# A perceiver layer on one core: the experts' work reordered by row tile, with smaller moves in the opening, the middle and the feed-forward part

## The chip, the core and the metric

The kernel runs on one core of one Trainium2 chip. The metric is the device time of one execution in microseconds (us); less is better. A core has a matrix engine (TensorE, PE in the rows, with its weight loads as PEld), VectorE (DVE), ScalarE (ACT), GpSimd (POOL) and a queue engine (SyncE, SP) that here issues transfers. Engines run their own instruction lists in order and meet only at semaphores: an instruction with a wait holds back all that stands behind it on its engine.

## What is computed

The input x has 256 rows of 512 channels, the context 25088 rows of 512 channels, all in float32.

```python
x = x + cross_attention(layernorm(x), ctx)     # 16 heads of 32, keys and values from ctx, output weights w_o
y = layernorm(x)
r = rmsnorm(y) * norm_w
u = y + conv3(r) + scan(h = tanh(a) * h + b * r)          # along the rows
x = x + u + (silu(z @ w_gate) * (z @ w_up)) @ w_down      # z = rmsnorm(u) * mlp_w, hidden 2048, biases left out here
z3 = layernorm(x)
rw = routing(z3)                               # 16 experts: softmax over those with a positive logit, else the best two
q, k, v = (sum_e rw[:, e] * (z3 @ w[e]) for w in (q_proj, k_proj, v_proj))    # 64 wide
attn = softmax(causal(q @ k.T / 8)) @ v
out = x + sum_e (rw[:, e] * attn) @ o_proj[e]
```

## The kernel before

All is one program of hand-written instruction lists, one list for each engine, with hand-set semaphores; their written order is the order on the chip. The 256 rows are two row tiles of 128 (`QT = 2`, index `t`). Products that must be accurate are done in three passes: each factor is split into a rounded "high" part (made by ScalarE, `hi_part`) and the "low" rest (made by VectorE, `lo_part`, one subtraction), and high×high, high×low and low×high are added in a PSUM bank. PSUM has eight banks of 512 floats, `ps[:, bank]`.

**Opening.** x, the weights and the first context blocks come in. `begin` makes the first block's keys and values by the list `STEPS`: K 0 to 3 and V 0 to 3, each 12 products of 128x512 in alternating banks 7 and 6 (`start_bank`). A product waits until the bank's previous result has been read, so K 2 waits for the low part of K 0 (L1227). A sample of scores gives the softmax maxima.

**Main loop.** 49 context blocks of 512 keys. For each block TensorE makes the scores (16 steps, `scores`, L635), the weighted sums (`weighted_sum`, L647) and the next block's keys and values (L605, L608), ScalarE the exponentials, VectorE their sums and low parts. The last block has no next one: TensorE goes through its 16 steps in pairs, two scores, two weighted sums, with the last four steps' denominators taken directly.

**Middle.** `finish` divides by the denominators and projects the attention output (L754) into banks 6 and 7, the four head groups `g` outside and the tiles inside. VectorE adds x (`x1`), takes the moments of both tiles (L1359, L1361), ScalarE the root (L1098, whose table of functions is loaded first), TensorE turns `y0` and `z` by transposes, ScalarE copies them, VectorE runs the scan and the convolution, adds both (L1394, `state_added`) and then `zT` (L1398) to give the input of the feed-forward part; its scaled high parts are `zz_hi`.

**Feed-forward.** 16 steps `f`. TensorE makes gate and up (24 products of 128x256), VectorE scales them (`scaled`), ScalarE applies the function, VectorE multiplies (`hT`), ScalarE takes the high part, VectorE the low part (L1429, `h_lo`); the `down` product of step f−2 (L833, six products of 128x512) follows the gate products of step f.

**Experts.** After the last `down`, VectorE makes x2, its moments and z3, TensorE turns z3 (L871), ScalarE and VectorE split it. Six projections follow (`proj_made`, L923; 24 products of 128x512 each), in the order q tile 0, q tile 1, k 0, k 1, v 0, v 1, with the routing logits (L880) after the first. VectorE makes the routing weights (L1471 to L1501; five of its operations cover all pairs of experts, 128x512), and from then on for each projection one weighing (`weighted`, L1513) and one sum (L1518). The low parts of the value weights and the output weights (L1337) lie between these. Attention of both tiles follows the last projection: scores, a causal mask by GpSimd (L562), row maxima, exponentials, transposes, `attended`, then `mixed` (L1531), its transposes, its split, and the output products (L955), 24 for each tile. The last VectorE addition (L1542) and the store end the kernel.

## Time and profile before

| | |
|---|---|
| Median of 3 runs | 2044.21 us (2042.7 to 2044.54) |
| Profiled execution, its own time | 2044.4 us |
| Its span in the trace | 2042.7 us (1.7 us lie around it) |
| TensorE busy | 1993.7 us, 98% |
| VectorE, ScalarE, GpSimd busy | 1472.2, 1073.5, 18.8 us |
| Mean granted TensorE clock | 0.992 |

Read the shares with care: the main loop is seven eighths of the span, and hides what the other stages do. The rows below therefore begin with a table by stage. Its stages are the opening (to 51.13 us), the 48 blocks of the loop (to 1836.72), the last block (to 1858.77), the middle (to 1887.69), the feed-forward part (to 1967.20) and the experts (to 2042.70).

### The profile page before, as it was taken

What the parts mean: (1) busy time and instruction counts of PE and PEld (TensorE: products, weight loads), DVE (VectorE), ACT (ScalarE), POOL (GpSimd) and SP (SyncE); (2) the same over time, 40 slices, a digit from 0 to 9 for tenths busy, and PEclk for the clock granted to TensorE, in tenths of its full rate; (3) what the DMA queues carried; (4) which work ended last, traced back from release to release, by engine and by line L of the source; (5) the groups of instructions that cost most, each with busy time, mean ns of one, the idle gap of its engine ahead of it and who ended that gap; (6) DMA issues with size and microseconds to landing.
All of it is one profiled execution on the core that took longest, in us unless ns stands there. A gap on an engine that the chain in (4) does not pass through costs nothing.

```text
span 2042.7 us, 40597 instructions
## 1 busy us (share of the span) xinstructions
PE 1993.7 (98%) x15073; PEld 1585.6 (78%) x15073; DVE 1472.2 (72%) x1572; ACT 1073.5 (53%) x1279; POOL 18.8 (1%) x23
## 2 busy tenths in 40 slices
PE   8999999999999999999999999999999999996987
PEld 6877787778777877787778777877877787774876
DVE  5777777777777777777777777777777777767676
ACT  3555555555555555555555555555555555546451
POOL 1000000000000000000000000000000000001000
PEclk9999999999999999999999999999999999998999
DMA  6444445445444454454444544544445445438220
GB/s 205 123 114 118 100 112 133 101 102 125 113 116 100 113 133 99 100 130 113 112 103 113 130 99 101 132 113 110 106 113 127 100 102 134 111 73 293 83 83 11
DMA packets 112807, 234.79 MB, mean 115 GB/s; under 512 B 20129, under 2 KB 21889, under 8 KB 106497
## 3 DMA queue, kind: packets, MB, share of 16 engines
q1 hardware_dynamic: 112770, 234.32, 46.1%
q8 instruction: 21, 0.34, 0.1%
q14 instruction: 16, 0.13, 0.0%
HBM read 77.95 MB, written 0.54 MB: 38 GB/s over the span
## 4 chain that ended last, share of the span: by engine, by line
PE 92%; DVE 5%; ACT 2%; DMA 1%; issue 1%; SPq 0%; DVEq 0%; ACTq 0%
PE ps L605 26%; PE ps L608 26%; PE ps L635 19%; PE ps L647 17%; DMA arena<-in_wv 1%; PE ps L923 1%; PE ps L955 1%; DVE wgate_r L1337 1%; DVE wdown L1518 0%; DVE wdown_r L1337 0%; DVE wup_r L1337 0%; DVE x_sb L1420 0%; ACT x_sb L1124 0%; DVE arena L1424 0%; DMA wgate<-in_wgate 0%
## 5 line engine op out<-in xcount | busy, mean ns | idle before, releaser
L1242 DVE TENSOR_TENSOR arena<-arena 128x1024 f32<-128x1024 f32 x392 | 480.3, 1225 | 387.8 <-ACT arena L997 367.0
L997 ACT ACTIVATE arena<-ps 128x1024 f32<-128x1024 f32 x392 | 380.9, 1024 | 468.8 <-PE ps L635 388.0
L1242 DVE TENSOR_TENSOR arena<-arena,probs_high 128x1024 f32<-128x1024 f32 x388 | 475.1, 1225 | 56.6 <-ACT probs_high L997 32.1
L635 PEld LDWEIGHTS ps<-q_stack,k_stack 97*128 97x128 f32 x3136 | 421.2, 190 | 67.1 <-issue 40.3
L635 PE MATMUL ps<-q_stack,k_stack 97*128 97x256 f32 x3136 | 449.9, 286 | 1.6 <-ACT arena L997 0.8
L997 ACT ACTIVATE probs_high<-ps 128x1024 f32<-128x1024 f32 x392 | 380.0, 1025 | 115.9 <-DVE arena L1242 79.0
L608 PE MATMUL ps<-ctx_high,w_split 128*128 128x512 f32 x1568 | 394.0, 393 | 2.6 <-DVE k_split L1227 2.6
L605 PE MATMUL ps<-w_split,ctx_high 128*128 128x512 f32 x1568 | 392.8, 392 | 0.0
L608 PEld LDWEIGHTS ps<-ctx_high,w_split 128*128 128x128 f32 x1568 | 282.6, 189 | 53.7 <-DVE k_split L1227 3.0
L605 PEld LDWEIGHTS ps<-w_split,ctx_high 128*128 128x128 f32 x1568 | 281.7, 189 | 50.6
L1004 ACT ACTIVATE k_split<-ps,small 128x512 fp32r<-128x512 f32 x196 | 135.0, 689 | 244.2 <-PE ps L608 244.2
L608 PE MATMUL ps<-staging_r,w_split 128*128 128x512 f32 x784 | 210.1, 390 | 0.0
L605 PE MATMUL ps<-w_split,staging_r 128*128 128x512 f32 x784 | 209.6, 389 | 0.0
L647 PE MATMUL ps<-arena 128*32 128x256 f32 x3136 | 189.9, 382 | 0.0
L647 PE MATMUL ps<-probs_high,arena 128*32 128x256 f32 x3136 | 188.0, 379 | 0.0
L1227 DVE SCALAR_TENSOR_TENSOR k_split<-ps,small,k_split 128x512 fp32r<-128x512 f32 x196 | 146.9, 750 | 46.4 <-ACT k_split L1004 46.4
L608 PEld LDWEIGHTS ps<-staging_r,w_split 128*128 128x128 f32 x784 | 147.7, 188 | 30.8
L605 PEld LDWEIGHTS ps<-w_split,staging_r 128*128 128x128 f32 x784 | 147.1, 188 | 30.6
L647 PEld LDWEIGHTS ps<-arena 128*32 128x32 f32 x3136 | 91.7, 109 | 84.5 <-issue 33.8
L647 PEld LDWEIGHTS ps<-probs_high,arena 128*32 128x32 f32 x3136 | 101.6, 110 | 67.2
L1234 DVE TENSOR_TENSOR arena<-ps,rows 128x512 f32<-128x512 f32 x196 | 134.0, 684 | 5.6 <-PE ps L605 5.6
L1269 DVE TENSOR_TENSOR staging_r<-staging,ctx_high 128x512 fp32r<-128x512 f32 x188 | 128.1, 681 | 0.0
(222 smaller groups left out, 736.7 us busy)
## 6 DMA issues: line engine op xcount, KB each, us to landing
k_stack<-k_split SPq DMA_DIRECT2D x1176, 128.0 KB, 2.5
staging<-in_ctx SPq DMA_DIRECT2D x49, 1024.0 KB, 5.5
wup<-in_wup SPq DMA_DIRECT2D x2, 2048.0 KB, 12.6
wup<-in_wproj SPq DMA_DIRECT2D x2, 2048.0 KB, 10.8
wgate<-in_wgate SPq DMA_DIRECT2D x1, 3072.0 KB, 15.9
wdown<-in_wdown SPq DMA_DIRECT2D x1, 3072.0 KB, 24.3
wgate<-in_wproj SPq DMA_DIRECT2D x1, 2048.0 KB, 8.9
oproj<-in_oproj SPq DMA_DIRECT2D x1, 2048.0 KB, 13.5
```

Of the source, the lines that this page charges most:

```text
L605: mm = pe.matmul(ps[:, bank, :], context(b, s)[:, c, n * P:(n + 1) * P], w_sb[:, 2 + w, c, :], start=(i == 0), stop=(i == len(terms) - 1))
L608: mm = pe.matmul(ps[:, bank, :], w_sb[:, w, c, n * P:(n + 1) * P], context(b, s)[:, c, :], start=(i == 0), stop=(i == len(terms) - 1))
L635: mm = pe.matmul(ps[:, 2 * (s % 2) + j // 2, (j % 2) * T:(j % 2 + 1) * T], stk[0:STACK, HG * g + j, kt * P:(kt + 1) * P], q_stk[0:STACK, H ...
L647: mm = pe.matmul(ps[j * DH:(j + 1) * DH, 4 + g // 2, (g % 2) * T:(g % 2 + 1) * T], v_sb[:, b[1], kt, (HG * g + j) * DH:(HG * g + j + 1) * DH],
L923: mm = pe.matmul(ps[:, PROJ_BANK[i] + half, :], z_part[:, c, t * P:(t + 1) * P], w_part[:, c, :], start=(n == 0 and c == 0), stop=(n == 2 ...
L955: mm = pe.matmul(ps[:, 2 + t, :], m[:, e, t * P:(t + 1) * P], w[:, e, :], start=(i == 0 and e == 0), stop=(i == 2 and e == ET - 1))
L997: act.activation(probs(s), ps[:, 2 * (s % 2):2 * (s % 2) + 2, :], ACT.Exp, scale=SCALE).then_inc(exp_done, 1)
L1004: act.activation(k_sb[:, 0, g, :], ps[:, bank, :], ACT.Identity, bias=par("b_k")[:, g:g + 1]).then_inc(kh_done, 1)
L1227: v.scalar_tensor_tensor(k_sb[:, 1, g, :], ps[:, bank, :], par("b_k")[:, g:g + 1], k_sb[:, 0, g, :].bitcast(F32), ALU.add, ALU.subtract).t ...
L1234: v.tensor_tensor(v_sb[:, b[1], kt, :], ps[:, bank, :], rows[:, 0, :], ALU.add).then_inc(v_done, 1)
L1242: v.tensor_tensor(acc[:, HG * g:HG * (g + 1), :], acc[:, HG * g:HG * (g + 1), :], probs(s), ALU.add).then_inc(summed, 1)
L1269: v.tensor_tensor(context(b, 1)[:, c], staging[:, b[1], c], context(b, 0)[:, c].bitcast(F32), ALU.subtract).then_inc(ctx_lo_done, 1)
```

## The change

It touches every stage but the loop. Opening: the idle TensorE runs products of ones with ones whose result nobody reads (`idle_products`), K 2 goes to bank 3 (`START_BANKS`), and ScalarE makes one exponential of one column before the loop. Last block: TensorE goes by groups of four scores and four weighted sums; VectorE adds 14 of the 16 steps' exponentials instead of 12. Middle: the output projection goes tile by tile, the moments follow tile by tile, the root comes ahead of `gate_hi`, 20 idle products stand ahead of the transposes, and z is turned by products with the identity into a bank to which TensorE adds the scanned state, so that VectorE's four additions L1394 and the copy of z fall away. Feed-forward: the low part of step f−1 (`h_low`) stands after the scaling of step f instead of the end of step f−1; two of the low parts `expert_lo(0, ·)` come a step or so earlier. Experts: z3 by tile with idle products between; projections in the order of `ORDER` (q, k, v of tile 0, then of tile 1); tile 0's attention beside tile 1's projections; tile 0's output products ahead of tile 1's attention; the mask added by TensorE (identity times `causal`); the routing's five pair operations replaced by about ten small ones on 128x32; the low parts of the value and output weights made by GpSimd; the output weights' and value weights' high parts (ScalarE) ahead of the gating exponential. No transfer is added, removed or moved.

```diff
-PROJ_BANK = [0, 6, 2, 0, 6, 0]
+PROJ_BANK = [0, 6, 2, 0, 6, 2]
+ORDER = [(0, 0), (1, 0), (2, 0), (0, 1), (1, 1), (2, 1)]
...
+START_BANKS = [7, 6, 3, 7, 6, 7, 6, 7]
...
+            for half in range(2):
+                pool.wait_ge(hi_done["wv_e"], half + 1)
+                pool.tensor_tensor(chunk(wproj_lo[2], half), chunk(wproj[2], half), chunk(wproj_hi[2], half).bitcast(F32),
+                                   ALU.subtract).then_inc(lo_done["wv_e"], 1)
+            pool.wait_ge(hi_done["oproj"], 1)
+            for half in range(2):
+                part = slice(half * ET // 2, (half + 1) * ET // 2)
+                pool.tensor_tensor(oproj_lo[:, part, :], oproj[:, part, :], oproj_hi[:, part, :].bitcast(F32),
+                                   ALU.subtract).then_inc(lo_done["oproj"], 1)
...
+            def idle_products(n, bank):
+
+                for _ in range(n):
+                    pe.matmul(ps[:, bank, 0:P], ones[:, :], ones[:, :], start=True, stop=True)
...
+            idle_products(18, 7)
             pe.wait_ge(pad_set, 1)
             open_sums(q_pad)
+            idle_products(5, 7)
...
+                        for g in range(G):
+                            for s in range(KT * g + 2, KT * g + 6):
                                 if s < SLOTS:
                                     scores(r, b, s)
-                            for s in (2 * k, 2 * k + 1):
+                            if g > 0:
+                                pe.wait_ge(summed, r.sums(b) + KT * g)
+                                sum_denominators(g - 1, g == 1)
...
+                        for s in (SLOTS - 2, SLOTS - 1):
+                            for j in range(HG):
+                                denominators(G - 1, j, probs(s)[:, j, :])
+                        pe.wait_ge(summed, r.past_sums + ADDED)
...
+            idle_products(20, 5)
...
+            for c in range(CT):
+                for t in range(QT):
+                    pe.matmul(ps[:, c, t * P:(t + 1) * P], z[:, t, c * P:(c + 1) * P], ident[:, :], start=(t == 0), stop=False,
+                              skip_group_check=True)
+            for c in range(CT):
+                pe.wait_ge(scanned, c + 1)
+                pe.matmul(ps[:, c, 0:T], ident[:, :], state[:, c, :], start=False, stop=True, skip_group_check=True
+                          ).then_inc(z_turned, 1)
...
+            idle_products(12, 5)
             for t in range(QT):
+                pe.wait_ge(z3_ready, t + 1)
                 for c in range(CT):
+                    mm = pe.transpose(ps[:, 2 + t, c * P:(c + 1) * P], z3[:, t, c * P:(c + 1) * P], ident[:, :])
+                mm.then_inc(z3_turned, 1)
+                if t == 0:
+                    idle_products(4, 5)
...
+            for i, (w, t) in enumerate(ORDER):
+                name = ("wq_e", "wk_e", "wv_e")[w]
+                pe.wait_ge(z3_hi_done, t + 1)
                 pe.wait_ge(hi_done[name], 2)
+                if i == 2:
+                    pe.wait_ge(z3T_copied, QT)
+                if i >= 3:
+                    pe.wait_ge(proj_used, i - 2)
+                if i == 1:
+                    turn_logits()
+                if i == 4:
+                    turn_queries(0)
+                for half in range(2):
+                    if i == 4 and half == 1:
+                        expert_scores(0)
+                    if i == 5:
+                        if half == 0:
+                            turn_exps(0)
+                        else:
+                            attend_experts(0)
+                    cols = slice(half * 512, (half + 1) * 512)
...
+                        if n == 1:
+                            pe.wait_ge(lo_done[name], half + 1)
+                        if n == 2:
+                            pe.wait_ge(z3_lo_done, t + 1)
+                            if i == 5 and half == 1:
+                                turn_queries(1)
+                                turn_mixed(0)
...
+                if t == 1:
+                    attend_experts(1)
+                    turn_mixed(1)
...
+                act.activation(fewcol[:, 7, 0:1], ones[:, 0:1], ACT.Exp)
...
+            root(scales[:, :, :], var_ready, var_rooted, 2)
             gate_hi_part(0)
-            root(scales[:, :, :], var_ready, var_rooted, 2)
...
-            v.wait_ge(zT_copied, 1)
-            for c in range(CT):
-                v.wait_ge(state_added, c + 1)
-                v.tensor_tensor(xinT[:, c, :], zT[:, c, :], state[:, c, :], ALU.add).then_inc(xin_ready, 1)
+                v.wait_ge(z_turned, c + 1)
+                v.tensor_tensor(xinT[:, c, :], ps[:, c, 0:T], conv[:, c, :], ALU.add).then_inc(xin_ready, 1)
...
+                if f >= 1:
+                    h_low(f - 1)
...
+                if f in (FT - 3, FT - 2):
+                    expert_lo(0, f - FT + 3)
+            h_low(FT - 1)
...
+            chained(v.tensor_tensor(tied, logits, along_experts(fewcol[:, 0, :]), ALU.is_equal))
+            chained(v.tensor_tensor(tied, tied, countdown[:, :, :], ALU.mult))
+            chained(v.tensor_reduce(fewcol[:, 6, :], tied, AX_X, ALU.max))
+            chained(v.tensor_tensor(first_one, tied, along_experts(fewcol[:, 6, :]), ALU.is_equal))
+            chained(v.scalar_tensor_tensor(rest, first_one, LOWEST, logits, ALU.mult, ALU.add))
...
+            for i, (w, t) in enumerate(ORDER[:5]):
+                v.wait_ge(proj_made, i + 1)
+                weigh(i, t, slice(0, EXPERTS)).then_inc(proj_used, 1)
+                v.wait_ge(proj_used, i + 1)
+                add_up(qkv[:, w, t, :], i, slice(0, EXPERTS)).then_inc(qkv_ready, 1)
+                if i == 3:
+                    row_maximum(0)
+            out_weights(0)
+            mix(0)
+            v.wait_ge(last_half_made, 1)
+            chained(weigh(5, 1, slice(0, HE)))
+            chained(add_up(first_sum, 5, slice(0, HE)))
+            v.wait_ge(last_half_made, 2)
+            chained(weigh(5, 1, slice(HE, EXPERTS)))
+            row_maximum(1)
+            mix_low(0)
+            chained(add_up(qkv[:, 2, 1, :], 5, slice(HE, EXPERTS)))
+            v.tensor_tensor(qkv[:, 2, 1, :], qkv[:, 2, 1, :], first_sum, ALU.add).then_inc(qkv_ready, 1)
+            out_weights(1)
+            mix(1)
+            mix_low(1)
```

ScalarE, middle, before: the rows from the gate weights' high part (`gate_hi`) to the first part of the down weights (`staging_r<-wdown`); `scales` is the root, `staging<-ps` the copies of the turned y and, second, of the turned z.

```order
L1084 ACTIVATE gate_hi<-wgate 128x2048
L1098 ACT_TABLE_LOAD
L1098 ACTIVATE scales<-scales 128x4
L1103 ACTIVATE staging<-ps 128x1024
L1107 ACTIVATE early<-staging,taps 128x256 x4
L1109 ACTIVATE early<-staging,small,taps 128x256 x4
L1112 ACTIVATE staging<-ps 128x1024
L1084 ACTIVATE staging_r<-wdown 128x2048
```

The same place on ScalarE in the changed kernel.

```order
L1169 ACT_TABLE_LOAD
L1169 ACTIVATE scales<-scales 128x4
L1149 ACTIVATE gate_hi<-wgate 128x2048
L1174 ACTIVATE staging<-ps 128x1024
L1178 ACTIVATE early<-staging,taps 128x256 x4
L1180 ACTIVATE early<-staging,small,taps 128x256 x4
L1149 ACTIVATE staging_r<-wdown 128x2048
L1186 ACTIVATE early_r<-staging,small 128x256 x4
```

The root and its table load now stand ahead of the gate weights' high part, and the second copy out of PSUM is gone.

TensorE, experts, before: from the last value projection of tile 1 (L923) to the first tile's output products (L955); L895 are the scores, L931 the turned exponentials, L938 the attention, L944 the turned mixed values.

```order
L923 MATMUL ps<-wgate_r,arena_r 128x512 x4
L895 MATMUL ps<-wdown 128x256 x2
L923 MATMUL ps<-wgate_r,arena_r 128x512 x4
L923 MATMUL ps<-wup_r,arena_r 128x512 x4
L923 MATMUL ps<-wgate_r,arena_r 128x512 x4
L931 MATMUL ps<-ident,wdown 128x128 x4
L938 MATMUL ps<-wdown 128x64 x4
L944 MATMUL ps<-ident,wdown 128x128 x16
L955 MATMUL ps<-staging_r,wdown_r 128x512 x8
L955 MATMUL ps<-gate_hi,wdown_r 128x512 x8
L955 MATMUL ps<-staging_r,arena_r 128x512 x8
```

TensorE, experts, in the changed kernel: the last projection is L996, tile 0's attention L952, its turned mixed values L961, the output products L1019, tile 1's scores and mask L933 and L935.

```order
L952 MATMUL ps<-wdown 128x64
L996 MATMUL ps<-wgate_r,arena_r 128x512 x4
L996 MATMUL ps<-wup_r,arena_r 128x512 x4
L925 MATMUL ps<-ident,wdown 64x128 x2
L961 MATMUL ps<-ident,wdown 128x128 x8
L996 MATMUL ps<-wgate_r,arena_r 128x512 x4
L933 MATMUL ps<-wdown 128x256
L935 MATMUL ps<-causal,ident 128x128
L1019 MATMUL ps<-staging_r,wdown_r 128x512 x8
L1019 MATMUL ps<-gate_hi,wdown_r 128x512 x8
L942 MATMUL ps<-ident,wdown 128x128 x2
L1019 MATMUL ps<-staging_r,arena_r 128x512 x8
```

Tile 0's attention, queries and transposes now stand between pieces of the last projection, and tile 1's turned exponentials (L942) between tile 0's output products.

GpSimd, from the low parts of the up weights to the end, before.

```order
L523 TENSOR_TENSOR wup_r<-wup,arena_r 128x4x512 x2
L529 UNCONDITIONAL_BRANCH
L556 MEMSET before 128x256
L558 AFFINE_SELECT before<-before 128x256
L562 AFFINE_SELECT wdown<-wdown 128x512
L91 UNCONDITIONAL_BRANCH
```

GpSimd, the same stretch, in the changed kernel.

```order
L536 TENSOR_TENSOR wup_r<-wup,arena_r 128x4x512 x2
L542 UNCONDITIONAL_BRANCH
L569 MEMSET causal 128x128
L571 AFFINE_SELECT causal<-causal 128x128
L574 MEMSET countdown 128x2 x16
L578 TENSOR_TENSOR wup_r<-wup,wgate_r 128x4x512 x2
L583 TENSOR_TENSOR gate_hi<-oproj,staging_r 128x2048 x2
```

The mask on the scores is gone from GpSimd; the low parts of the value weights (`wup_r`) and of the output weights (`gate_hi<-oproj`) have come to it, four operations of 128x2048.

## Rows read from the trace of the kernel before

**Rows 1.** Stage table: stretch, us, busy PE PEld DVE ACT POOL, clock, DMA, GB/s.
```profile
0.00:51.13 51.13, 41.57 (x179) 34.15 (x180) 26.75 (x37) 18.45 (x25) 8.37 (x18) 0.97 0.66 205
51.13:1836.72 1785.59, 1785.59 (x13825) 1415.77 (x13825) 1303.89 (x1347) 966.33 (x1149) 0.00 (x0) 1.00 0.47 112
1836.72:1858.77 22.05, 21.16 (x260) 13.75 (x256) 14.70 (x13) 17.23 (x18) 0.71 (x1) 1.00 0.83 273
1858.77:1887.69 28.92, 12.68 (x67) 7.35 (x67) 20.76 (x45) 15.38 (x21) 9.07 (x4) 0.79 0.83 315
1887.69:1967.20 79.51, 75.20 (x496) 68.16 (x496) 53.74 (x68) 37.60 (x50) 0.00 (x0) 0.97 0.20 75
1967.20:2042.70 75.50, 57.50 (x252) 46.45 (x252) 52.37 (x67) 18.54 (x19) 0.62 (x1) 0.91 0.11 41
```

**Rows 2.** Timeline, opening: start us, us, engine, line, count [idle before <-releaser].
```profile
22.16 1.22 DVE L1217 TENSOR_TENSOR arena<-ps,small 128x1024 f32<-128x1024 f32 x1
...
28.27 3.11 PE L608 MATMUL ps<-ctx_high,w_split 128*128 128x512 f32 x8 [2.60 <-DVE k_split L1227]
```

**Rows 3.** Stage table of three stretches, columns as in rows 1.
```profile
28.27:33.49 5.22, 5.22 (x20) 4.26 (x20) 1.35 (x2) 1.27 (x3) 2.20 (x3) 0.67 0.81 193
...
1887.69:1892.60 4.91, 4.91 (x23) 4.91 (x24) 0.79 (x3) 1.17 (x4) 0.00 (x0) 0.50 0.05 16
...
1970.00:1978.00 8.00, 5.00 (x15) 4.02 (x16) 7.72 (x15) 2.88 (x4) 0.00 (x0) 0.58 0.56 211
```

**Rows 4.** Timeline, last block: weight loads of the scores of two steps.
```profile
1841.59 1.00 PEld L635 LDWEIGHTS ps<-q_stack,k_stack 97*128 97x128 f32 x8 [0.41 <-ACT arena L997]
```

**Rows 5.** Timeline, middle: from the output projection to the feed-forward input.
```profile
1862.45 7.13 PE L754 MATMUL ps<-staging,early 128*128 128x512 f32 x16
...
1870.42 1.43 DVE L1359 BATCH_NORM_STATS2 stats<-early 128x6 f32<-128x512 f32 x2
...
1871.88 0.40 DVE L1361 BATCH_NORM_AGGREGATE mv<-stats 128x2 f32<-128x6 f32 x2
...
1872.62 1.28 ACT L1098 ACT_TABLE_LOAD   x1
...
1884.14 1.42 DVE L1394 TENSOR_TENSOR early<-early 128x256 f32<-128x256 f32 x4
...
1885.93 1.71 ACT L1117 ACTIVATE early_r<-staging,small 128x256 fp32r<-128x256 f32 x4 [1.52 <-DVE staging L1398]
```

**Rows 6.** Timeline, feed-forward: first down product, two gate steps, last down product.
```profile
1902.63 0.47 PE L833 MATMUL ps<-staging_r,arena_r 128*128 128x512 f32 x1 [1.23 <-DVE wdown_r L1337]
...
1949.74 0.64 PE L855 MATMUL ps<-early_r,gate_hi 128*128 128x256 f32 x4
...
1954.00 0.64 PE L855 MATMUL ps<-early_r,gate_hi 128*128 128x256 f32 x4
...
1965.54 0.50 PE L833 MATMUL ps<-staging_r,arena_r 128*128 128x512 f32 x1 [1.49 <-DVE arena_r L1429]
```

**Rows 7.** Timeline, experts: first four projection products, and eight later weight loads.
```profile
1974.96 2.07 PE L923 MATMUL ps<-arena_r 128*128 128x512 f32 x4 [1.11 <-ACT arena_r L1149]
...
1988.14 1.77 PEld L923 LDWEIGHTS ps<-arena_r 128*128 128x128 f32 x8
```

**Rows 8.** Timeline, VectorE, experts: first routing step, first weighing, its sum, low part.
```profile
1983.88 0.19 DVE L1471 TENSOR_TENSOR route<-ps,scales 128x32 f32<-128x32 f32 x1 [5.38 <-PE ps L880]
...
1990.91 1.22 DVE L1513 TENSOR_TENSOR wdown<-ps,route 128x1024 f32<-128x1024 f32 x1
...
1992.16 2.00 DVE L1518 TENSOR_REDUCE wdown<-wdown 128x64 f32<-128x1024 f32 x1
...
1994.08 2.28 DVE L1337 TENSOR_TENSOR wup_r<-wup,wgate_r 128x2048 fp32r<-128x2048 f32 x1
```

**Rows 9.** Costliest groups after 1834 us: GpSimd low parts (busy, mean ns | idle).
```profile
L523 POOL TENSOR_TENSOR wup_r<-wup,arena_r 128x2048 fp32r<-128x2048 f32 x2 | 9.0, 4525 | 1827.6 <-ACT arena_r L1043 1827.6
```

**Rows 10.** Timeline, end: the last VectorE add.
```profile
2039.47 0.69 DVE L1542 TENSOR_TENSOR early<-ps,early 128x512 f32<-128x512 f32 x1 [4.75 <-PE ps L955]
```

More of the change, by code:

```diff
@@ L71, with left_by @@
 PRODUCTS = [step for step in STEPS if step[0] in "KV"]
+START_BANKS = [7, 6, 3, 7, 6, 7, 6, 7]
 def start_bank(kind, n):
-    return 7 - PRODUCTS.index((kind, n)) % 2
+    return START_BANKS[PRODUCTS.index((kind, n))]
+def left_by(kind, n):
+    i = PRODUCTS.index((kind, n))
+    same = [m for m in range(i) if START_BANKS[m] == START_BANKS[i]]
+    return PRODUCTS[same[-1]] if same else None
 SMALL = {}
@@ L1272, in sum_block @@
                 def sum_block(b, first, last, load):
-                    for s in range(SLOTS - KT if last else SLOTS):
+                    for s in range(SLOTS - 2 if last else SLOTS):
                         sum_exps(r, b, s, first)
@@ L1478, in _ @@
-            v.tensor_tensor(route[:, 4], gated, along_experts(fewcol[:, 1, :]), ALU.subtract).then_inc(shifted, 1)
-            chained(v.tensor_reduce(fewcol[:, 2, :], active, AX_X, ALU.max))
-            chained(v.tensor_scalar(fewcol[:, 2, :], fewcol[:, 2, :], -1.0, 1.0, ALU.mult, ALU.add))
-            each = [P, QT, EXPERTS, EXPERTS]
-            own = logits.rearrange("p t (e o) -> p t e o", o=1).to_broadcast(each)
-            other = logits.rearrange("p t (o e) -> p t o e", o=1).to_broadcast(each)
@@ L1486, in _ @@
-            chained(v.tensor_tensor(ahead, other, own, ALU.is_gt))
-            chained(v.tensor_tensor(equal, other, own, ALU.is_equal))
-            v.wait_ge(before_set, 2)
-            chained(v.tensor_tensor(equal, equal, before.rearrange("p (o e) f -> p o e f", o=1).to_broadcast(each), ALU.mult))
-            chained(v.tensor_tensor(ahead, ahead, equal, ALU.add))
-            chained(v.tensor_reduce(chosen, ahead, AX_X, ALU.add))
-            chained(v.tensor_scalar(chosen, chosen, 2.0, None, ALU.is_lt))
+            chained(v.tensor_scalar(fewcol[:, 2, :], fewcol[:, 0, :], 0.0, None, ALU.is_le))
@@ new lines, in _ @@
+            tied, first_one, rest, tied_next, second_one = (ranked[:, i] for i in range(5))
+            v.wait_ge(countdown_set, EXPERTS)
+            chained(v.tensor_tensor(tied, logits, along_experts(fewcol[:, 0, :]), ALU.is_equal))
[3 more added lines that the diff above has]
+            chained(v.scalar_tensor_tensor(rest, first_one, LOWEST, logits, ALU.mult, ALU.add))
@@ new lines, in add_up, with row_maximum @@
+            def add_up(dst, i, experts):
+                return v.tensor_reduce(dst, weighted[:, i % 2, experts.start * EH:experts.stop * EH].rearrange(
+                    "p (e d) -> p d e", d=EH), AX_X, ALU.add)
+            def row_maximum(t):
+                v.wait_ge(escores_made, t + 1)
+                chained(v.tensor_reduce(fewcol[:, 6, t:t + 1], ps[:, 4 + t, 0:(t + 1) * P], AX_X, ALU.max))
+                v.tensor_scalar(fewcol[:, 4, t:t + 1], fewcol[:, 6, t:t + 1], -(float(EH) ** -0.5), None, ALU.mult
+                                ).then_inc(rowmax_ready, 1)
@@ new lines, in out_weights, with mix @@
+            def out_weights(t):
+                v.wait_ge(pr_ready, t + 1)
+                chained(v.reciprocal(fewcol[:, 7, t:t + 1], fewcol[:, 5, t:t + 1]))
+                chained(v.tensor_scalar(route[:, 4, t, :], weights[:, t, :], fewcol[:, 7, t:t + 1], None, ALU.mult))
+            def mix(t):
+                v.wait_ge(attended, t + 1)
+                at = 2 * P * (1 - t)
+                for half in range(2):
+                    experts = slice(half * HE, (half + 1) * HE)
+                    v.tensor_tensor(mixed[:, t, half * HE * EH:(half + 1) * HE * EH].rearrange("p (e d) -> p e d", e=HE),
+                                    ps[:, 4 + t, at:at + EH].rearrange("p (o d) -> p o d", o=1).to_broadcast([P, HE, EH]),
+                                    route[:, 4, t, experts].rearrange("p (e o) -> p e o", o=1).to_broadcast([P, HE, EH]),
+                                    ALU.mult).then_inc(mixed_ready, 1)
```

378 lines of the change are left out of this document (170 added, 208 removed).

## The prediction

> **What bounds the kernel now.** I read the stage table first [rows 1]. In the loop TensorE is busy for all of 1785.59 us at full clock; the change touches nothing there, so at most the other 257.1 us can move. In those, TensorE stands idle for 9.6 us in the opening, 0.9 in the last block, 16.2 in the middle, 4.3 in the feed-forward part and 18.0 in the experts, 49 in all. The clock is the second thing to read: it is 0.67 where K 2 starts again after a wait, 0.50 (the lower level, 1.2 GHz) in the first feed-forward step and 0.58 in the first projections [rows 3], each time after TensorE had waited for VectorE or ScalarE. The reader is to see that outside the loop idle TensorE costs twice, first as the wait, then as slow products. Third, the timeline at each such wait shows what ended it, and that is what the change has to shorten.
>
> **Opening.** K 2 starts at 28.27 after 2.60 us idle, let go by VectorE's k_split [rows 2]. In bank 3 it no longer waits for K 0's low part, but only for the query bias, done at 22.16 + 1.22 = 23.4, so it follows K 1 directly: −2.6. The stretch 28.27 to 33.49 ran at 0.67 [rows 3]; at full clock that is 0.67 × 5.22 = 3.5 us of work, 3.7 with a margin for loads between them (my estimate): −1.5. Together **−4.1**. K 0 itself still waits for the context's low parts, so the idle products before it gain nothing, and they cost nothing, since the input is not there yet; if they were late they would show ahead of the first transposes. Bounds: 0 (K 3 and the samples become the wait) to −4.7.
>
> **Last block.** Eight changes between scores and weighted sums become four, and each cost TensorE 0.41 [rows 4]: −1.6. Against it, four score steps in a row need four exponentials, and ScalarE is already busy for 17.2 of these 22.05 us [rows 1]; VectorE adds two steps more ahead of the denominators. I take **0**, bounds −1 and +1.5.
>
> **Middle.** With the projection going tile by tile, tile 0 is finished at half of the 7.13 us, and its statistics (1.43 / 2) and aggregate (0.40 / 2) leave the path [rows 5]: −0.9. The table load (1.28, begun only at 1872.62, when `gate_hi` was through [rows 5]) is done while ScalarE waits: −1.3. `gate_hi` now follows the root and is needed only by VectorE's `gate_lo`, later, so it is covered. The 20 idle products, priced near one product of the experts (0.226, from [rows 7]; I take 0.215 each), last 4.3 us from the projection's end, and hold the transposes, which could begin 4.0 after it, back by 0.3: +0.3. The four additions of the scan to the convolution, 1.42 us of VectorE beginning at 1884.14, go to TensorE, which waits there: −1.4. `zz_hi` begins at 1885.93 [rows 5]; its forecast is 1882.6: **−3.3**. Bounds: −1.5 (the added products on z run at half clock and are late) to −5.7, where the idle products keep the clock up into the first gate step: 4.91 us at 0.50 [rows 3] would become 2.5, −2.4.
>
> **Feed-forward.** From the first down product, 1902.63, to the last, 1965.54, are 62.9 us [rows 6]. A step without a stall lasts from 1949.74 to 1954.00, 4.26 us [rows 6]; the longer steps are those in which VectorE or ScalarE does a 128x2048 part (2.28 [rows 8]) ahead of `h_lo` that the down product waits for. With `h_low` one step later in VectorE's list but the down product two steps behind, the part comes out of its way: 13 steps × 4.26 + 3.1 for the last two down products and their wait = 58.5, −4.4. The first down product still waits for `down_lo(0)`, +0.1. **−4.3**, bounds −1 (VectorE, busy for 53.7 of 79.5 [rows 1], stays late by its own work) and −5.
>
> **Experts.** I count from D = 1965.54, the start of the last down product [rows 6]. Before, the first projection begins at D+9.4 [rows 7], routing at D+18.3, the first weighing at D+25.4 [rows 8], the last addition at D+73.9 [rows 10]. What TensorE has to do afterwards is known: 8 groups of 24 products of 128x512 (six projections, two output products). Eight weight loads take 1.77 at full clock [rows 7], 0.22 each, 0.226 with the gaps: 5.42 a group, 43.4 in all.
> First projection: one tile's addition, statistics (0.7), aggregate (0.2), subtraction, four transposes and half of the copy stand ahead of it instead of two tiles', an estimate of 3.6 less: D+5.8, with the clock kept up by the idle products. Then 32.5 for six projections, 1.85 for the logits, and 3.0, an estimate, for the small products between them (tile 0's turns, scores, attention, tile 1's scores and mask; 16 small loads in [rows 7]'s measure are 3.5): tile 0's output products begin at D+43.2 and end at D+48.8. Tile 1's `mixed` is ready 2.85 later, D+51.65; 5.4 more and 0.3 to the addition give D+57.35: **−16.6**.
> This holds if VectorE keeps up. The routing starts at D+13.3. Some 26 operations of 128x32 at 0.19 plus issue, 0.22 each, make 5.7 and the wait for the exponential 0.5: the first weighing at D+19.5. It ends at D+20.7 (1.22 [rows 8]). The fourth projection needs its bank at D+5.8 + 16.3 + 1.85 = D+24.0: 3.2 to spare. From there each projection costs VectorE 1.22 + 2.00 = 3.2 [rows 8] against TensorE's 5.4. That is so only because four low parts of 2.28 [rows 8] have left VectorE.
> GpSimd makes these at 4.525 each [rows 9]. Their high parts are ready from D+11.4; value weights D+15.9 and D+20.4, needed from D+22; output weights D+29.4, needed at D+45. So they are covered by the products; without this cover the last one would hold the output products.
>
> No row here shows VectorE reading two SBUF tiles while GpSimd runs such a subtraction: beside rows 9, VectorE had one operand in PSUM. The Trainium skill ("SBUF — State Buffer", section "Who interferes with whom") says that a VectorE instruction with two SBUF inputs contends with a GpSimd instruction that reads SBUF, and that the port pair is locked for a whole instruction. By that rule the gain below would be about 15 us smaller, and the case is worked out below as a rival.
>
> **Sum.** −4.1 + 0 − 3.3 − 4.3 − 16.6 = −28.3. Against the profiled execution's 2044.4 (span 2042.7 and 1.7 around it) that is **2016.0**; the median of the runs, 2044.21, is 0.2 lower. A measurement of this kernel tells about 0.2%, 4 us, from no change.
>
> **Rivals.**
> Routing blocked by GpSimd: each of the four parts of 4.525 [rows 9] runs while VectorE's routing is at an operation with both operands in SBUF (L1472 is the second, L1501 the last), and each blocks one such operation to its end; between two parts one operation gets through. The first part begins at about D+13.1, behind VectorE's own last low part; four of them and three operations between end at D+31.8, and the 16 operations left take 3.5: first weighing D+35.3 instead of D+19.5, +15.8. TensorE has all three pairs of banks full by then and stands; 3.2 of the delay is its spare time, and about 2 are added for starting again at a low clock as in [rows 3]: +14.6, **2031**. For it: the parts stand back to back just where the routing stands, and most of its operations have two SBUF operands. Against it: no row shows it. The page of the Trainium skill named above states this mechanism as a rule.
> Tail overlap lost: `mix(0)` and `out_weights(0)` stand ahead of the weighing of the last projection, and TensorE takes its turns in order, so one late exponential on ScalarE (mixed high parts stand ahead of tile 1's exponential) holds projection products. Two or three waits of 1 to 2 us, as the one of 1.11 before the first projection [rows 7]: +2 to +6, **2018 to 2022**.
> Slower than before: GpSimd's parts stretched by VectorE's own traffic. They go one after another from D+11.4, and the output products wait for the last. They cost nothing until each takes (44.95 − 11.4) / 4 = 8.4 us, and eat all of the gain of 28.3 at 15.5 us each, 3.4 times 4.525 [rows 9]; at 16.5, **2048**. Nothing in the profile shows such a factor.
> Change without effect in the small stages: where idle products come too late, middle and opening give −2 instead of −7.4, **2021**; this lies within the second rival's times.
>
> **How the numbers follow.** Forecast 0.52 (its own range, from the bounds above, 2010 to 2021, where the unlikely ends don't add up), routing blocked 0.28 (2024 to 2034), overlap lost or small stages without effect 0.15, slower 0.03, about the same 0.02. The range must leave out no more than 0.2: 2010 takes in the −2.4 and the other lower bounds, 2032 takes the blocked case at its price and half of its spread. All but the last two cases are faster by far more than 4 us: faster 0.95, same 0.02, slower 0.03.
>
> **What would show it.** Opening: K 2 without an idle gap, and the loop's start 4 us earlier. Middle: the root before `gate_hi`, no table load on the path, `zz_hi` 3.3 earlier relative to the last block's end. Feed-forward: 58.6 from first to last down product. Experts: first weighing at D+19.5 (blocked: over D+30, with VectorE's 128x32 operations lasting up to 4.5 each), TensorE idle for under 5 us from the first projection to the end, GpSimd's four parts at 4.5 each. Wrong would be a last addition later than D+65, whatever the opening gives.

## The result, and the profile after

The changed kernel takes 2041.05 us (median of 20 runs, 2039.1 to 2042.56) against 2044.47 (20 runs, 2041.82 to 2047.02). The ratio is 0.9981, 95% interval [0.9975, 0.9987]: faster by 3.4 us, which is clear of zero but less than the 0.2% named in the prediction. Forecast were 2016.0 and a range from 2010 to 2032. The profiled execution has a span of 2039.4 us, 3.3 less than before.

The stage table of the changed kernel, with the same stages and columns as [rows 1]:

```profile
0.00:46.21 46.21, 42.22 (x226) 36.39 (x226) 26.66 (x37) 19.73 (x27) 8.37 (x18) 1.00 0.72 216
46.21:1831.82 1785.61, 1785.61 (x13825) 1415.77 (x13825) 1304.64 (x1347) 965.23 (x1148) 0.00 (x0) 1.00 0.48 112
1831.82:1856.92 25.10, 22.20 (x244) 14.00 (x240) 17.16 (x14) 17.01 (x17) 0.27 (x1) 0.93 0.82 267
1856.92:1889.83 32.91, 20.42 (x122) 13.95 (x122) 19.51 (x41) 14.36 (x20) 9.66 (x20) 0.92 0.69 258
1889.83:1964.80 74.97, 73.81 (x498) 68.87 (x499) 54.22 (x68) 37.99 (x50) 0.00 (x0) 0.97 0.19 70
1964.80:2039.40 74.60, 58.11 (x286) 47.21 (x284) 58.53 (x78) 18.54 (x24) 19.44 (x4) 0.90 0.13 51
```

The loop is what it was. The surprise lies in three stages: the experts took 75.50 us and take 74.60, the middle took 28.92 and takes 32.91, the last block took 22.05 and takes 25.10. The opening is 4.9 shorter. Cut at the same events in both traces, the change splits as follows (D is the start of the last down product, 1965.54 before and 1963.12 after).

| Term of the sum | From, to | Before | After | Measured | Forecast |
|---|---|---|---|---|---|
| Opening | start, first scores | 51.13 | 46.21 | −4.9 | −4.1 |
| Last block | first scores, first reciprocal | 22.05 | 25.10 | +3.0 | 0 |
| Middle | first reciprocal, `zz_hi` | 27.16 | 31.16 | +4.0 | −3.3 |
| Feed-forward | first down, last down product | 62.91 | 58.37 | −4.5 | −4.3 |
| Experts | D, last addition | 73.93 | 73.16 | −0.8 | −16.6 |
| Sum | | | | −3.2 | −28.3 |

Two terms came as forecast, the opening and the feed-forward part. In the opening, TensorE goes from K 1 (its last four products at 23.92) into K 2 (24.83) without a gap, where [rows 2] had 2.60 us:

```profile
23.92 1.07 PE L637 MATMUL ps<-staging_r,w_split 128*128 128x512 f32 x4
...
24.83 1.98 PE L637 MATMUL ps<-ctx_high,w_split 128*128 128x512 f32 x8
...
46.21 1.22 PE L666 MATMUL ps<-q_stack,k_stack 97*128 97x256 f32 x8 [0.78 <-DVE arena L1309]
```

K 2 begins 3.4 us earlier than at 28.27 (forecast 2.6; K 0 had begun 0.5 earlier too), and from its start to the first scores are 21.4 us instead of 22.9, −1.5 as forecast.

The last block, TensorE. Four score steps in a row wait for ScalarE's exponentials, and the 32 weighted sums behind them take 3.53 us instead of some 1.9, with a granted clock of 0.66 from 1836 to 1841 us:

```profile
1833.67 0.73 PE L666 MATMUL ps<-q_stack,k_stack 97*128 97x256 f32 x4 [0.64 <-ACT arena L1061]
...
1834.59 0.74 PE L666 MATMUL ps<-q_stack,k_stack 97*128 97x256 f32 x4 [0.18 <-ACT arena L1061]
...
1837.14 3.53 PE L678 MATMUL ps<-arena 128*32 128x256 f32 x32
```

The middle, TensorE with VectorE and ScalarE. The table load is off the path, and `y0` begins 13.3 us behind the reciprocal at 1856.92, where it was 15.6 in before. But TensorE begins its idle products (L593; each of the 20 stands in the rows as two, so they are 40) only at 1869.15, issues 13 of the 40, then nothing for 4.09 us:

```profile
1856.92 1.76 DVE L1361 RECIPROCAL early<-ps 128x256 f32<-128x256 f32 x1 [3.55 <-PE ps L716]
...
1864.64 1.28 ACT L1169 ACT_TABLE_LOAD   x1 [4.89 <-issue]
...
1869.15 1.72 PE L593 MATMUL ps<-ones 128*128 128x128 f32 x13 [1.41 <-issue]
...
1870.25 1.00 DVE L1439 TENSOR_SCALAR early<-early,mv,scales 128x512 f32<-128x512 f32 x2
...
1874.96 4.59 PE L593 MATMUL ps<-ones 128*128 128x128 f32 x27 [4.09 <-issue]
```

So the transposes start at 1879.39, 8.6 us after the first half of `y0` is done (1870.75), instead of 0.1. From their start to `zz_hi` are 8.7 us, 11.0 in before: 0.9 of the difference is the transposes at full clock; the rest, 1.4, fits what the four additions were forecast to give. The feed-forward part follows as it was:

```profile
1879.39 1.04 PE L829 MATMUL ps<-ident,early 128*128 128x128 f32 x8
...
1888.08 1.70 ACT L1186 ACTIVATE early_r<-staging,small 128x256 fp32r<-128x256 f32 x4 [1.09 <-DVE staging L1459]
...
1904.75 0.47 PE L868 MATMUL ps<-staging_r,arena_r 128*128 128x512 f32 x1 [1.15 <-DVE arena_r L1474]
```

The experts: VectorE, GpSimd, TensorE in order of time.

```profile
1963.12 0.19 PEld L868 LDWEIGHTS ps<-staging_r,arena_r 128*128 128x128 f32 x1 [0.41 <-DVE arena_r L1474]
...
1969.00 1.17 PE L996 MATMUL ps<-arena_r 128*128 128x512 f32 x4
...
1973.78 2.29 DVE L1412 TENSOR_TENSOR wup_r<-wup,arena_r 128x2048 fp32r<-128x2048 f32 x1
...
1974.65 5.92 POOL L578 TENSOR_TENSOR wup_r<-wup,wgate_r 128x2048 fp32r<-128x2048 f32 x1 [107.92 <-ACT wgate_r L1149]
...
1976.46 0.19 DVE L1538 TENSOR_TENSOR route<-ps,scales 128x32 f32<-128x32 f32 x1 [0.38 <-PE ps L917]
...
1976.68 3.94 DVE L1539 TENSOR_TENSOR route<-route,siggate 128x32 f32<-128x32 f32 x1
...
1980.65 4.51 DVE L1541 TENSOR_SCALAR route<-route 128x32 f32<-128x32 f32 x1
...
1985.08 9.00 POOL L583 TENSOR_TENSOR gate_hi<-oproj,staging_r 128x2048 fp32r<-128x2048 f32 x2
...
1985.20 0.19 DVE L1542 TENSOR_REDUCE fewcol<-route 128x2 f32<-128x32 f32 x1
...
1985.42 4.24 DVE L1543 TENSOR_SCALAR fewcol<-fewcol 128x2 f32<-128x2 f32 x1
...
1989.70 4.44 DVE L1544 TENSOR_TENSOR route<-route,fewcol 128x32 f32<-128x32 f32 x1
...
1994.06 0.17 DVE L1545 TENSOR_SCALAR route<-route 128x32 f32<-128x32 f32 x1
...
1998.48 1.23 DVE L1576 TENSOR_TENSOR wdown<-ps,route 128x1024 f32<-128x1024 f32 x1
...
1999.85 2.04 PE L996 MATMUL ps<-arena_r 128*128 128x512 f32 x4 [12.39 <-DVE wdown L1576]
...
2036.28 0.69 DVE L1636 TENSOR_TENSOR early<-ps,early 128x512 f32<-128x512 f32 x1 [3.92 <-PE ps L1019]
```

The reader is to see the four long VectorE instructions. L1539, L1541, L1543 and L1544 have 128x32 or 128x2 elements, and last 3.94, 4.51, 4.24 and 4.44 us, where L1545 of the same shape lasts 0.17. Each ends where one of GpSimd's four parts ends: the first part runs from 1974.65 to 1980.57, L1539 to 1980.62; the four parts are over at 1994.08, and so is the last long instruction at 1994.14. It goes the other way too: GpSimd's first part lasts 5.92 us, the others 4.5 to 4.6, and for its first 1.4 us VectorE's own last low part (L1412, two SBUF operands) was still running. The first weighing comes at D+35.4, and TensorE waits 12.39 us for it.

### The profile page after: what moved, and what is told of

The parts are those of the page before. It is cut to its first block, busy times and chain, and to the rows that moved or that the text cites. A ratio compares the mean times of both kernels' runs of the same rounds, so it can differ in the third digit from the quotient of the medians.

```text
span 2039.4 us, 40876 instructions
## 1 busy us (share of the span) xinstructions
PE 2002.4 (98%) x15192; PEld 1596.2 (78%) x15192; DVE 1480.7 (73%) x1582; ACT 1072.9 (53%) x1284; POOL 37.7 (2%) x42
## 4 chain that ended last, share of the span: by engine, by line
PE 96%; DVE 2%; issue 1%; ACT 1%; DMA 1%; SPq 0%; ACTq 0%; DVEq 0%
PE ps L637 26%; PE ps L634 26%; PE ps L666 19%; PE ps L678 17%; PE ps L890 2%; PE ps L996 1%; PE ps L868 1%; PE ps L1019 1%; DMA arena<-in_wk 1%; PE ps L593 0%; PE ps L786 0%; DVE route L1541 0%; DVE route L1544 0%; DVE fewcol L1543 0%; DVE route L1539 0%
```

## The experiments

All are edits of the changed kernel, each timed beside before on the same chip. The losses are first taken out one by one, then together; the rest asks what single terms are worth.

**Routing operands in PSUM.** GpSimd's parts stay as they are. What changes is where VectorE's routing steps read and write; two of them change places, and one copy is added at their end.

```diff
-            logits, gated, active, weights = (route[:, i] for i in range(4))
+            logits, tied, tied_next, second_one, chosen_raw, chosen, shared = (at_bank5[:, i] for i in range(7))
...
-            chained(v.tensor_scalar(fewcol[:, 1, :], fewcol[:, 0, :], 0.0, None, ALU.max))
+            chained(v.tensor_reduce(few5[:, 1, :], gated, AX_X, ALU.max))
```

> The changed kernel, but every routing operation of VectorE that had all its operands in SBUF now has one of them in PSUM (bank 5), and one-operand operations read PSUM; GpSimd's four low parts and all else stay. Theory A (the four 128x2048 subtractions on GpSimd hold a port pair, and a VectorE operation that needs the second SBUF read waits to the end of one): the four operations that lasted 3.94, 4.51, 4.24 and 4.44 us fall to about 0.2, the first weighing comes at about D+20 instead of D+35.3 (D: start of the last down product), TensorE's 12.4 us wait for it goes, and the time falls by 13 to 15 us to about 2027. Rival B (GpSimd's subtractions slow VectorE's short operations whatever they read): first weighing stays near D+35, time 2041 within 2.

Measured: 2026.26 us, ratio 0.9907 [0.9892, 0.9922]; 14.8 less than the changed kernel. VectorE and GpSimd, same place:

```profile
1974.79 10.50 POOL L580 TENSOR_TENSOR wup_r<-wup,wgate_r 128x2048 fp32r<-128x2048 f32 x2 [107.90 <-ACT wgate_r L1151]
...
1976.60 0.20 DVE L1541 TENSOR_TENSOR ps<-ps,scales 128x32 f32<-128x32 f32 x1 [0.38 <-PE ps L919]
...
1976.84 0.20 DVE L1542 TENSOR_TENSOR ps<-ps,siggate 128x32 f32<-128x32 f32 x1
...
1977.07 0.19 DVE L1544 TENSOR_SCALAR route<-ps 128x32 f32<-128x32 f32 x1
...
1978.08 0.17 DVE L1549 TENSOR_SCALAR ps<-ps 128x2 f32<-128x2 f32 x1
...
1983.02 1.23 DVE L1579 TENSOR_TENSOR wdown<-ps,route 128x1024 f32<-128x1024 f32 x1
```

With one operand in PSUM, beside the same GpSimd instructions, each step lasts 0.17 to 0.20. First weighing at D+19.7 (D is 1963.28 here, by the same product), last addition at D+58.4; the wait of 12.4 us is gone, and from the routing to the end TensorE has no wait over 0.9. Theory A holds in every number; rival B is out.

**Low parts on VectorE.** The other way to end the meeting of the two engines.

```diff
-            for half in range(2):
-                pool.wait_ge(hi_done["wv_e"], half + 1)
...
             v.tensor_tensor(route[:, 4], gated, along_experts(fewcol[:, 1, :]), ALU.subtract).then_inc(shifted, 1)
+            expert_lo(2, 0)
+            expert_lo(2, 1)
...
+                if i in (1, 2):
+                    oproj_lo_part(i - 1)
```

> The changed kernel with the four low parts back on VectorE: the two of the value weights behind the routing's shift (L1544), the two of the output weights behind the second and third projection's sum. Theory A: routing operations last about 0.2 each, the two low parts add 4.6, the first weighing comes at about D+24.5, and the time falls by 11 to 14 us to about 2028. Rival C (without GpSimd, VectorE's load is the bound again): each weighing comes late by what the four parts of 2.28 take, 9.1 us, so that the time is 2035 or more.

Measured: 2034.79 us (2030.67 to 2035.21), ratio 0.995 [0.9937, 0.9964]. The first weighing comes 10.0 us behind the first routing step (1973.86); 5.7 and two parts of 2.28 make 10.3:

```profile
1983.90 1.22 DVE L1572 TENSOR_TENSOR wdown<-ps,route 128x1024 f32<-128x1024 f32 x1
```

So the blocking is gone here too, but the time is 6.8 more than theory A gave: the last addition is 51.8 us behind the first routing step, 45.1 with GpSimd and PSUM. VectorE's load does come back, in part, as rival C said.

**No idle products in the middle.**

```diff
-            idle_products(20, 5)
```

> The changed kernel without the 20 idle products ahead of the y transposes. Theory D (the products themselves and the 4.1 us in which TensorE issued nothing between them stand on the path): the transposes begin when y0 is ready, 8.0 us earlier, run at the lower clock (+0.9), and the time falls by about 7 us to 2034. Rival E (TensorE has nothing to issue until that moment for a reason that has nothing to do with the idle products, such as its instructions arriving late beside the weight loads): the stall of 4.1 us stays in some form in the same place, and the time falls by only 3 us, to 2038.

Measured: 2032.65 us, ratio 0.9942 [0.9929, 0.9956]. The reciprocal is at 1855.88, `zz_hi` 23.55 us behind it instead of 31.16:

```profile
1869.81 1.97 PE L828 MATMUL ps<-ident,early 128*128 128x128 f32 x8 [3.11 <-DVE early L1438]
...
1871.57 1.28 PE L835 MATMUL ps<-ident,arena 128*128 128x128 f32 x5
...
1874.06 1.39 PE L835 MATMUL ps<-ident,arena 128*128 128x128 f32 x11 [1.21 <-issue]
```

The transposes start 0.1 after the first `y0` half. A gap is still there, 1.21 us, and it falls after the same number of products, 8 + 5 = 13, though these are other products. It ends 18.2 us behind the reciprocal, as in the changed kernel (1874.96 − 1856.92 = 18.0). Theory D has the size right; what stops TensorE behind the thirteenth product is not that these are idle products.

**Last block as before.**

```diff
-ADDED = SLOTS * NB - 2
+ADDED = SLOTS * NB - KT
...
-                        for g in range(G):
-                            for s in range(KT * g + 2, KT * g + 6):
+                        for k in range(PAIRS):
+                            for s in (2 * k + 2, 2 * k + 3):
```

> The changed kernel with the last block as before (pairs of scores and weighted sums, 12 sums by VectorE, the last four steps' denominators taken directly). Theory F (the order by groups of four waits for exponentials, and the clock that falls to 0.66 behind these waits makes the first 32 weighted sums slow): the stretch from the last block's first scores to the first reciprocal falls from 25.1 to 22.05 us, granted clock 1.00, time 2038. Rival G (the stretch is longer because the transfers of the next weights now begin earlier beside it): it stays near 25 us, time 2041.

Measured: 2032.20 us, ratio 0.9939 [0.9926, 0.9953], 5.8 less than expected. The last block takes 22.05 us at full clock:

```profile
1831.39:1853.44 22.05, 21.16 (x260) 13.74 (x256) 14.71 (x13) 17.24 (x18) 0.71 (x1) 1.00 0.91 296
```

Rival G is out. The order, with the two steps more that VectorE adds, costs 1.5 us: in the three runs above, which have the order of the change, the loop and the last block together took 1809.1 us, 1807.6 here. The other 1.6 of the changed kernel's 3.0 is the lower clock of the 32 weighted sums, which only some executions show: two of the six profiles with this order, none of the six with the old one, of which one has a dip of the same size at the loop's start instead. What brings it on stays open. The unexpected rest: the gap of 4.1 us among the idle products is gone. The old last block has 16 more TensorE products, and so what was the thirteenth idle product's place in the program is now in the output projection, ahead of the idle products.

**Three edits together**: routing in PSUM, no idle products in the middle, old last block.

> Routing operands in PSUM, no idle products in the middle, last block in the old order, all else as changed. If the three losses are apart from each other, they add: 15 us for the routing, some 7 to 8 for the middle (stretch from the first reciprocal to the scaled high parts 22 to 24 us instead of 31.2), 1.5 for the last block: time 2041 - 24 = 2017, within 3. If they share one cause or hide each other: 2022 or more.

Measured: **2016.06 us** (2015.75 to 2017.04), ratio 0.986 [0.9845, 0.9875], the fastest kernel here. The stages from the last block on:

```profile
1833.00:1855.13 22.13, 21.25 (x260) 13.78 (x256) 14.70 (x12) 17.23 (x17) 0.71 (x1) 1.00 0.91 295
1855.13:1880.45 25.32, 15.59 (x83) 9.34 (x83) 19.33 (x41) 14.37 (x20) 9.23 (x20) 0.93 0.77 293
1880.45:1955.00 74.55, 73.40 (x502) 68.48 (x503) 54.61 (x69) 38.40 (x50) 0.00 (x0) 0.98 0.24 90
1955.00:2014.50 59.50, 55.36 (x281) 45.34 (x280) 42.37 (x78) 18.12 (x24) 19.66 (x4) 0.99 0.16 60
```

The losses add. First to last down product 58.4, first weighing at D+19.7, last addition at D+58.45.

**The same with the idle products kept.**

```diff
+            idle_products(20, 5)
```

> As the run with the three edits, but with the 20 idle products in the middle kept. Theory D' (two costs: 40 products of ones that begin 1.5 us late and end after y0 is ready, about 2 us net, and a wait for instructions that falls at a fixed instruction number and ends at a fixed time, about 18 us behind the first reciprocal, beside the weight loads; with the old last block it falls ahead of the idle products and is hidden): the stretch from the first reciprocal to the scaled high parts is 25.6 us, no gap over 2 us among the idle products, time 2 to 3 us above the run with the three edits. Rival: the gap of 4 us belongs to the idle products, and the stretch is 29 us or more.

Measured: 2018.88 us (2017.46 to 2020.19), ratio 0.9872 [0.9857, 0.9887], 2.8 more. TensorE in the middle:

```profile
1867.93 4.73 PE L595 MATMUL ps<-ones 128*128 128x128 f32 x40 [1.59 <-issue]
...
1872.50 1.04 PE L834 MATMUL ps<-ident,early 128*128 128x128 f32 x8
```

All 40 go through in 4.73 us without a gap, and the transposes still start 2.7 us after the first half of `y0` is done (1869.27 + 0.5). From the reciprocal to `zz_hi` 25.66 us. This is D': the idle products cost 2.1 by themselves (23.56 in the run before), and the gap with what follows it 5.5 more (31.16).

**Banks and `h_low` undone.**

```diff
-START_BANKS = [7, 6, 3, 7, 6, 7, 6, 7]
+START_BANKS = [7, 6, 7, 6, 7, 6, 7, 6]
...
-                if f >= 1:
-                    h_low(f - 1)
...
+                h_low(f)
```

> The changed kernel with the first block's banks in turns of 7 and 6 again, and the feed-forward low part at the end of its own step again: two stages that don't touch. My terms: the loop begins 4 us later than the 46 to 48 us of the changed kernel (K 2 waits 2.6 us for K 0's low part, and its products run at a lower clock behind it), and the stretch from the first to the last down product is 62.9 us instead of 58.4; time 2041 + 8.5 = 2049.5. Rival: the idle products of the opening keep the clock, so that the banks are worth only the wait, 2.6 us; 2048.

Measured: 2052.31 us, ratio 1.0034 [1.0021, 1.0048]: 11.3 more than the changed kernel, 2.8 more than expected. The loop begins at 51.09, 4.9 later, and K 2 waits again:

```profile
28.23 2.64 PE L637 MATMUL ps<-ctx_high,w_split 128*128 128x512 f32 x8 [2.92 <-DVE k_split L1300]
```

From the first to the last down product 64.0 us instead of 58.4 (62.9 expected: here the two expert parts are also placed as in the change). Both terms stand, the second a little larger.

**No idle products in the opening and at z3.**

```diff
-            idle_products(18, 7)
-            idle_products(5, 7)
...
-            idle_products(12, 5)
...
-                    idle_products(4, 5)
```

> The changed kernel without the idle products of the opening (18 and 5) and of the turn of z3 (12 and 4); those of the middle stay. Forecast of the prediction: the opening does not change (the loop begins at 46 to 48 us), and the first projection begins about 1 us later at a clock near 0.6, which costs 1 to 2 us. The 46 products fewer ahead of the middle move the instruction that had to be waited for behind the 40 idle products, by the theory of a fixed instruction number: no gap of 4 us among them, and the stretch from the first reciprocal to the scaled high parts falls from 31.2 to 26 to 28 us; time 2041 - 4 + 1.5 = 2038. If the gap belongs to the idle products it stays at 4 us, and the time is 2042 or more.

Measured: 2034.75 us (2033.26 to 2037.68), ratio 0.9953 [0.9939, 0.9966]. This is some 3 us less than expected. The loop begins at 46.04: the opening's idle products do nothing, as forecast. The logits come 1.4 us later (D+14.75), but the blocked routing hides it. In the middle, with 46 products fewer ahead of them in the rows (the opening's 23), the 40 go through without a gap, and from the reciprocal to `zz_hi` are 25.6 us (expected 26 to 28):

```profile
1869.02 4.73 PE L593 MATMUL ps<-ones 128*128 128x128 f32 x40 [1.51 <-issue]
```

A gap that goes away when products some 1860 us earlier are removed hangs on where in the program the instruction stands, not on what it does.

**Three edits, and no idle products at z3.**

> The run with the three edits, also without the idle products at the turn of z3 (12 and 4). In the run without them under the blocked routing, the logits came 1.4 us later and the routing hid it. Theory H (where routing no longer blocks, the clock behind the z3 turn counts): the logits come at about D+14.7 instead of D+13.3 and the time is 1 to 1.5 us above the 2016.1 of the three edits. Rival: the first weighing had slack, and the time is the same within 0.5.

Measured: 2017.87 us (2014.44 to 2018.19), ratio 0.9865 [0.9848, 0.9881]. Logits at D+14.7, last addition at D+59.8 instead of 58.45 in the profile: theory H by the trace, 1.4. The times give 1.8, but from another chip and with ranges that overlap, so they alone do not show it.

**Three edits, but low parts on VectorE.**

> No idle products in the middle, the last block in the old order, and the low parts of the value and output weights on VectorE as in the run that had them there, routing in SBUF: against the run with the three edits this says what GpSimd's four parts are worth once they block nothing. From the two runs before (last addition 45.1 us behind the first routing step with GpSimd, 51.8 with VectorE): 6.7 us, time 2022.7. If VectorE's time is hidden beside TensorE's products: 2018 or less.

Measured: 2022.55 us (2022.08 to 2025.06), ratio 0.9897 [0.9881, 0.9914]; 6.5 more than with GpSimd and PSUM (D+65.1 against D+58.45). That is what GpSimd's four parts are worth when they block nothing, against VectorE doing two of them ahead of the first weighing; another place on VectorE was not tried.

## Why the prediction was wrong

It failed in two steps, and was short in a third.

**The routing, "some 26 operations of 128x32 at 0.19 plus issue, 0.22 each, make 5.7".** With the wait for the exponential (0.5) they made 22.0, from 1976.46 to 1998.48, and of the −16.6 of the experts −0.8 was left. GpSimd's parts were priced only by whether their results come in time, and they do (over at D+31.0, needed at D+45); what they do to VectorE while they run stood in the forecast at nothing, and was left to a rival with a chance of 0.28. That rival had the mechanism and nearly the numbers: first weighing D+35.3 against 35.4 measured, +14.6 us on the time against the 14.8 that PSUM operands gave back; with these the step came at D+19.7, near the forecast's D+19.5. The Trainium skill ("SBUF — State Buffer", section "Who interferes with whom") states the rule, that VectorE's second SBUF read is shared with GpSimd and locked for a whole instruction, and the trace agrees with it: 3.94 to 4.51 us each, ended by the end of a GpSimd part; free were the operation with a PSUM operand (L1538, 0.19) and the reduction (L1542, 0.19). L1541 and L1543 were also held with one tensor operand each; the same section names `tensor_scalar` among those that may take the pair. No row of before showed two such instructions side by side, and that silence was counted for the cheaper case.

**The middle, "they hold the transposes, which could begin 4.0 after it, back by 0.3".** They held them back by 8.5. `y0` was ready 3.0 us after the projection's end, not 4.0, because the −0.9 and −1.3 of the same sum came true and the 4.0 did not count them in full (5.4 in before, less 2.2, is 3.2). The idle products began 1.4 late, not at the projection's end (in the code the branch around a second path, `general_path`, stands between the two; that it takes the 1.4 is not shown); they take 4.7 without a gap, so that they cost 2.1 and not 0.3; and the gap of 4.09 came on top, with what follows it 5.5. For the gap the profile names nothing that TensorE waited for. In this window the transfers run at 417 GB/s, nearly all of the 16 DMA engines' time, and one transfer of 0.02 MB lands on an instruction queue:

```profile
GB/s 433 375 492 386 421 445 433 328 433 433 480 339 421 421 421 421 421 421 456 421 480 351 421 421 386 386 421 421 386 421 386 421 456 386 386 456 456 386 386 456
...
q8 instruction: 1, 0.02, 0.8%
q14 instruction: 1, 0.01, 0.4%
```

The first line is the rate in 40 slices from 1869 to 1876 us, the others the two instruction queues (transfers, MB, share). Five other profiles have the order of the change in the last block. In the three that keep the idle products of the opening and the middle, a gap of 3.75 to 3.94 us follows the thirteenth or fourteenth of the 40. Without the 40 it falls behind as many products of another kind, and is 1.21 us; with 46 products fewer ahead it is gone, and so it is with the 16 more of the old last block. Where it shows, it ends 17.8 to 18.7 us behind the reciprocal. The 0.02 MB begin at 1872.6, 15.6 behind the reciprocal, and in the other eleven profiles, those without a gap too, 15.3 to 16.2 behind it: this time hardly changes, and what differs is how far TensorE has come by then. The Trainium skill ("Advanced Engine Details and Errata", section "ISA Cache") says that an engine's instruction cache has lines of 16 KB, 256 instructions; the 0.02 MB here, and 22 transfers of 0.36 MB on this queue in the whole run, agree. So the likeliest reading is that TensorE's next instructions were not there yet, and came late because weights are loading beside them. But no row says whose instructions the transfer holds, and no run moved the loads: the cause of the gap stays open, and shown is only that it belongs to a place in the program.

**The last block, 0 with bounds −1 and +1.5.** The order costs 1.5, the upper bound, and the profile had 1.6 more from a lower clock that not every execution has; what brings that on stays open. The four switches of 0.41 that were saved were not worth four score steps that each wait for an exponential.

What held: K 2's bank (−4.9, −4.4 by the median loop start of 46.8 us in the profiles of the changed kernel and of the first four experiments), the moments and the root by tile (−2.3 of −2.2), the four additions (−1.3 of −1.4), the feed-forward order (−4.5 of −4.3), the first projection at D+5.9 (5.8), and TensorE's bound on the experts, D+58.45 against D+57.35 once nothing blocks. The rival's own total of 2031 missed as well, by 10, since it took the other terms as forecast. In the experts' sum D+43.2 and 5.4 make D+48.6, not 48.8; the slip of 0.2 changes nothing.

The forecast's total, 2016.0, is what the kernel does when the three losses are taken out, 2016.06; that agreement is partly luck. In that execution the experts came 1.1 later than forecast and the opening 0.5; the middle, without its idle products, gave 0.3 more and the feed-forward part 0.2. The rest of the balance, 0.9, comes from a stretch that no term had: from `zz_hi` to the first down product it took 15.8 us instead of 16.7, as its first products ran at a clock of 0.50 for 3.0 us instead of 4.9.

## What to carry to other kernels

When work goes to an idle engine, price what it takes from its neighbour while it runs, not only when its result is due. A chain of small dependent steps beside long instructions can pay a whole long instruction for a small step: four of them cost some 16 us here, and an operand in PSUM took the chain out of the way, at no cost that the times show. Filler products for the clock belong only where the wait is surely longer than they are; here 40 of 4.7 us in a wait of 3.0 cost 2.1, and they shift every instruction behind them. When a bundle moves the time little, cut both traces at the same events before looking for one reason: here five terms, two of them good, hid behind −3.4 us.

## What the runs showed of the hardware

A 128x2 `tensor_scalar` on VectorE lasted 4.24 us beside GpSimd's subtraction and 0.17 with PSUM operands. TensorE stood 4.1 us at a fixed place of the program with nothing in the profile to wait for, and products removed some 1860 us earlier took that away. The first feed-forward step ran at a clock of 0.50 for 4.9 us in both traces, though in the second one 40 idle products had ended ten microseconds ahead of it.
